# Second layer of a fused cross-attention and FFN kernel: residual and result in one PSUM bank a batch, softmax sums applied by diagonal products

## The diff under test

The weighed values are now added in PSUM to a residual that TensorE has put there: for each batch one bank (of three in turn) takes first x3 through a product with the identity, then the probabilities times the values, and then the bias and the linear product, so that the result comes out of the same bank. The inverse sums of the softmax are no longer applied on VectorE: ScalarE makes two diagonal matrices of them, and the turn of the probabilities becomes a product with these diagonals. The statistics and the normalisation of x4 read the bank. The bias is one product of a row of ones with the bias row, where ScalarE copied it before. Ten contexts are made ahead of the cycles, where it was seven; their keys go through the bank that later holds the turned quantised rows, and the six later ones share the bank of the turned context. The order of the steps in a cycle changes on all engines, and the linear product of a batch comes one cycle later. Core of the diff:

```diff
         v_bank = ps("c_v_ps", [P, 512])
         v_ps = v_bank[0:CTX, 0:D]
-        g_bank = ps("c_g_ps", [P, 512])
-        g_ps = g_bank[:, 0:KC * CTX].rearrange("p (k c) -> p k c", k=KC)
+        xdT_bank = ps("c_xdT_ps", [P, 512])
+        xdT_ps = xdT_bank[:].rearrange("p (u k n) -> p u k n", u=2, k=KC)
+
+
+        early_g_ps = xdT_bank[:, 0:KC * CTX].rearrange("p (k c) -> p k c", k=KC)
+        late_g_ps = ctxT_bank[:, 256:256 + KC * CTX].rearrange("p (k c) -> p k c", k=KC)
         zp_ps = ps("c_zp_ps", [P, 512])
         z_ps = zp_ps[:, 0:2 * CTX].rearrange("p (u c) -> p u c", u=2)
         pT_ps = zp_ps[0:CTX, 256:512].rearrange("p (u n) -> p u n", u=2)
-        o_ps = ps("c_o_ps", T2)
-        xdT_ps = ps("c_xdT_ps", [P, 2, KC, P])
-        f_ps = ps("c_f_ps", T2)
+
+        f_ps = [ps(f"c_f_ps{i}", T2) for i in range(RING)]
 
         s_acc_in = [sem(f"c_acc{i}_loaded") for i in range(RING)]
...
-        CYCLES = range(-3, B + 3)
-
-
-
-        EARLY = 7
+        CYCLES = range(-4, B + 4)
+
+
+
...
                 load_x2(n)
+            for n in range(CTX_RING, CTX_RING + 2):
+                load_context(n)
             for s, value in past["added"]:
                 sp.wait_ge(s, value)
             for n in range(RING):
                 load_acc(n)
-            for n in range(CTX_RING, B):
+            for n in range(CTX_RING + 2, B):
                 load_context(n)
-            for c in CYCLES:
+            for c in range(-5, B + 4):
                 if exists(c - 2):
                     sp.wait_ge(s_o, c - 1)
                     sp.dma_start(rows(out, c - 2), o[c % 2][:]).then_inc(s_ost[c % 2], 16)
-                if exists(c + 5) and c + 5 >= RING:
-                    load_acc(c + 5)
+                if RING <= c + 5 < B:
                     load_x2(c + 5)
+                if RING <= c + 8 < B:
+                    load_acc(c + 8)
...
             pool.memset(tie[:], TIE * FP8_DOWN).then_inc(s_tie, 1)
+            pool.memset(ones[:], 1.0).then_inc(s_tie, 1)
             for c in CYCLES:
-                scale_back(c - 2)
-                inverse_std(N4, c - 1, s_xn4)
-                inverse_std(N3, c + 1, s_xn3)
+                inverse_std(NA, c + 3, s_x3)
+                inverse_std(N3, c + 2, s_xn3)
                 to_blocks(c - 1)
-                inverse_std(NA, c + 3, s_x3)
+                inverse_std(N4, c, s_xn4)
+                scale_back(c - 1)
...
                 dve.wait_ge(s_x2_in[n % RING], loaded(n))
+                ge(dve, s_o_p, n - 2)
...
             def stats_x4(n):
                 if not exists(n):
                     return
-                dve.wait_ge(s_x4, n + 1)
-                stats(N4, x4[n % 2], n)
+                dve.wait_ge(s_o_p, n + 1)
+                stats(N4, f_ps[n % RING], n)
...
-            def attended(n):
-                if not exists(n):
-                    return
-                i = n % 2
+            def inverse_sums(n):
+                if not exists(n):
+                    return
                 dve.wait_ge(s_e, n + 1)
-                dve.reciprocal(rs[i][:], psum_[i][:]).then_inc(s_rs, 1)
-                dve.wait_ge(s_rs, n + 1)
-                dve.wait_ge(s_o_p, n + 1)
-                ge(dve, s_f_p, n - 1)
-                ge(dve, s_xn4, n - 1)
-                for u in range(2):
-                    j = dve.scalar_tensor_tensor(out=x4[i][:, u, :], in0=o_ps[:, u, :],
-                                                 scalar=rs[i][:, u:u + 1], in1=x3[n % RING][:, u, :],
-                                                 op0=ALU.mult, op1=ALU.add)
-                j.then_inc(s_x4, 1)
+                ge(dve, s_dg, n - 1)
+                dve.reciprocal(rs[n % 2][:], psum_[n % 2][:]).then_inc(s_rs, 1)
...
             for c in CYCLES:
                 bounded(c)
-                stats_acc(c + 3)
                 residual(c + 2)
+                inverse_sums(c)
+                stats_x3(c + 2)
+                centre(c + 3)
                 scales(c - 1)
-                stats_x3(c + 2)
-                attended(c)
+                stats_acc(c + 4)
                 stats_x4(c)
-                centre(c + 3)
...
-                normalise(N4, xn4, x4, n, s_xn4)
+                normalise(N4, xn4, f_ps, n, s_xn4)
...
+            def diagonals(n):
+
+                if not exists(n):
+                    return
+                act.wait_ge(s_rs, n + 1)
+                ge(act, s_pT_p, n - 1)
+                for u in range(2):
+                    j = act.activation(dg[n % 2][:, u, :], ident[:], ACT.Identity,
+                                       scale=rs[n % 2][:, u:u + 1])
+                j.then_inc(s_dg, 1)
...
-                act.copy(o[n % 2][:], f_ps[:]).then_inc(s_o, 1)
-
-            def lay_bias(n):
-                if not exists(n):
-                    return
-                if n == 0:
-                    act.wait_ge(second["s_vec"], 32)
-                    act.wait_ge(s_fb, 1)
-                ge(act, s_o, n)
-                act.copy(f_ps[:], fb[:].unsqueeze(1).broadcast_to(T2)).then_inc(s_fb, 1)
+                act.copy(o[n % 2][:], f_ps[n % RING][:]).then_inc(s_o, 1)
 
...
             for c in CYCLES:
-                n = c + EARLY
-                exps(c)
-                normalise_x4(c - 1)
-                if late(n + 2):
-                    keep_keys(n + 2)
-                keep_probsT(c)
+                exps(c - 1)
+                normalise_x4(c - 2)
+                diagonals(c - 1)
+                keep_result(c - 4)
+                if EARLY < c + 11 < B:
+                    keep_context(c + 11)
+                keep_probsT(c - 1)
+                keep_xdT(c - 3)
+                keep_xnT(c)
                 normalise_x3(c + 1)
-                keep_result(c - 2)
-                lay_bias(c - 1)
-                if late(n + 3) and n + 3 > EARLY:
-                    keep_context(n + 3)
-                round_blocks(c - 1)
-                keep_xnT(c + 1)
-                if late(n + 1):
-                    keep_values(n + 1)
-                keep_xdT(c - 1)
+                if late(c + 11):
+                    keep_keys(c + 11)
+                round_blocks(c - 2)
+                if late(c + 11):
+                    keep_values(c + 11)
...
+                if n == 0:
+                    pe.wait_ge(s_g, EARLY)
                 pe.wait_ge(s_xd, n + 1)
...
             def start_result(n):
                 if not exists(n):
                     return
-
-                pe.wait_ge(s_x4, n + 1)
-                pe.wait_ge(s_fb, n + 2)
-                pe.matmul(f_ps[:].rearrange("p u d -> p (u d)"), ident[:],
-                          x4[n % 2][:].rearrange("p u d -> p (u d)"),
+                pe.wait_ge(s_x3, n + 1)
+                ge(pe, s_o, n - 2)
+                pe.matmul(f_ps[n % RING][:].rearrange("p u d -> p (u d)"), ident[:],
+                          x3[n % RING][:].rearrange("p u d -> p (u d)"),
+                          start=True, stop=False, skip_group_check=True)
+
+            def linear(n):
+                if not exists(n):
+                    return
+                if n == 0:
+                    pe.wait_ge(second["s_vec"], 32)
+                    pe.wait_ge(s_tie, 2)
+                pe.wait_ge(s_xdT, n + 1)
+                pe.matmul(f_ps[n % RING][:], ones[0:1, :],
+                          fb[0:1, :].unsqueeze(1).broadcast_to([1, 2, D]),
                           start=False, stop=False, skip_group_check=True)
-
-            def linear(n):
-                if not exists(n):
-                    return
-                pe.wait_ge(s_xdT, n + 1)
                 for u in range(2):
                     for k in range(KC):
-                        j = pe.matmul(f_ps[:, u, :], xdT[n % 2][:, u, k, :], wdT[:, k, :],
+                        j = pe.matmul(f_ps[n % RING][:, u, :], xdT[n % 2][:, u, k, :], wdT[:, k, :],
                                       start=False, stop=(k == KC - 1), skip_group_check=True)
                 j.then_inc(s_f_p, 1)
...
+                if n > EARLY:
+                    pe.wait_ge(s_g, n)
...
-                ge(pe, s_g, n)
+                if not late(n):
+                    ge(pe, s_g, n)
+                at = late_g_ps if late(n) else early_g_ps
                 for m in range(KC):
                     for k in range(KC):
-                        j = pe.matmul(g_ps[:, m, :], wkq[:, k, m * P:(m + 1) * P],
+                        j = pe.matmul(at[:, m, :], wkq[:, k, m * P:(m + 1) * P],
                                       ctxT[n % 2][:, k, :], start=(k == 0), stop=(k == KC - 1))
...
-                pe.wait_ge(s_e, n + 1)
+                pe.wait_ge(s_dg, n + 1)
                 ge(pe, s_pT, n)
                 for u in range(2):
-                    j = pe.transpose(pT_ps[:, u, :], pr[n % 2][:, u, :], ident[:])
+                    j = pe.matmul(pT_ps[:, u, :], pr[n % 2][:, u, :], dg[n % 2][:, u, :],
```

(65 more changed lines are left out.)

## What the kernel has to compute

```python
# layer 1 (x: output of layer 0, with the experts' layer norm added)
x = x + L1_xattn(layernorm(x), ctx, ctx, mask, Wq, Wk, Wv)   # ctx: 16 x 120 x 256
x = x + L1_ffn(layernorm(x), weight, bias)

def L1_xattn(q, k, v, mask, Wq, Wk, Wv):
    Z = (q @ Wq) @ (k @ Wk).T / sqrt(256)
    Z = where(mask == 0, -1e9, Z)
    return softmax(Z) @ (v @ Wv)

def L1_ffn(x, weight, bias):
    xq, xs = mx_quantize(x)        # blocks of 32, scale = max|block| / 7.5, fp6 grid
    wq, ws = mx_quantize(weight)
    return (xq * xs) @ (wq * ws).T + bias
```

## Where the time went without the edit

| | |
|---|---|
| time, median of 3 runs | 982.86 us (lowest 981.51) |
| profiled execution, its own time | 978.48 us |
| its span | 976.7 us |
| TensorE matmuls busy | 928.6 us (95%) |
| TensorE weight loads busy | 794.6 us (81%) |
| VectorE busy | 530.4 us (54%) |
| ScalarE busy | 518.9 us (53%) |
| GpSimd busy | 492.9 us (50%) |
| granted TensorE clock | 0.998 of full speed |

### Its profile

One profiled execution on the slowest core, in us unless ns is written; L12 is line 12 of the kernel. 1 busy time (PEld: TensorE's weight loads), 2 busy tenths in 40 slices (PEclk: granted clock), 3 DMA queues, 4 the chain that ended last, 5 costly groups with the idle time before them and its releaser, 6 DMA issues. The chain is left out here.

```text
span 976.7 us, 22054 instructions
## 1 busy us (share of the span) xinstructions
PE 928.6 (95%) x7133; PEld 794.6 (81%) x7133; DVE 530.4 (54%) x1300; ACT 518.9 (53%) x1310; POOL 492.9 (50%) x659
## 2 busy tenths in 40 slices
PE   5999999999989999999999999999999999899785
PEld 4777777777758998999999999999999998676553
DVE  2788898889874442542232232322322323899972
ACT  3777877777754743333333333333333333588774
POOL 2444344666653176855454343344444432577763
PEclk9999999999999999999999999999999999999999
DMA  5234454454533475434333222122222227433301
GB/s 168 91 121 151 137 171 137 101 163 149 157 110 105 125 145 73 37 50 54 56 50 44 45 33 37 31 34 44 34 36 42 33 48 188 127 98 98 98 34 44
DMA packets 86128, 85.39 MB, mean 87 GB/s; under 512 B 19297, under 2 KB 81185, under 8 KB 85889
## 3 DMA queue, kind: packets, MB, share of 16 engines
q1 hardware_dynamic: 70336, 65.28, 23.0%
q0 software_dynamic: 15680, 18.69, 13.2%
HBM read 52.54 MB, written 31.39 MB: 86 GB/s over the span
## 5 line engine op out<-in xcount | busy, mean ns | idle before, releaser
L1751 ACT ACTIVATE b_hiddenT<-b_H,b_b 128x128 f32<-128x128 f32 x568 | 161.9, 368 | 318.6 <-PE b_H L1581 318.5
L1581 PEld LDWEIGHTS b_H<-b_rowsT,b_w 128*128 128x128 f32 x2272 | 264.8, 192 | 4.7 <-issue 1.0
L1581 PE MATMUL b_H<-b_rowsT,b_w 128*128 128x128 f32 x2272 | 265.5, 275 | 0.4 <-issue 0.4
L1602 PE MATMUL b_Y<-w_sb,b_hiddenT 128*128 x1136 | 257.3, 380 | 1.3 <-issue 0.7
L1519 POOL DMA_INDIRECT ffn_rows<-b_y,b_slots x71 | 139.4, 1964 | 196.1 <-DVE b_y L1686 117.2
L1602 PEld LDWEIGHTS b_Y<-w_sb,b_hiddenT 128*128 128x128 f32 x1136 | 210.6, 190 | 27.7 <-issue 2.1
L1682 DVE TENSOR_TENSOR b_y<-b_Y,b_b 128x256 f32<-128x256 f32 x71 | 30.2, 425 | 299.2 <-PE b_Y L1602 294.2
L1669 DVE COPY b_w<-w_sb 128x2048 f32 x71 | 87.9, 1238 | 36.1 <-issue 29.1
L1508 POOL DMA_INDIRECT b_rows<-xn_rows,b_slots x71 | 76.1, 1071 | 49.2 <-PE b_xT L1570 29.7
L1243 ACT COPY a_probsT<-a_T 120x512 f32<-120x512 f32 x128 | 74.8, 584 | 47.4 <-PE a_T L939 41.0
L423 POOL DMA_INDIRECT buckets<-r_pay,r_place x64 | 66.8, 1043 | 45.7 <-DVE r_pay L373 20.4
(11 more groups left out here) (232 smaller groups left out, 1290.2 us busy)
## 6 DMA issues: line engine op xcount, KB each, us to landing
w_sb<-in_L_ffn_W SPq DMA_DIRECT2D x32, 512.0 KB, 4.8
x_rows<-a_x SPq DMA_DIRECT2D x32, 128.0 KB
xn_rows<-a_xn SPq DMA_DIRECT2D x32, 128.0 KB, 2.9
shared_rows<-a_shared SPq DMA_DIRECT2D x32, 128.0 KB, 4.6
b_spare<-shared_rows SPq DMA_DIRECT2D x16, 256.0 KB, 3.5
ffn_rows<-b_spare SPq DMA_DIRECT2D x16, 256.0 KB
c_x<-x_rows SPq DMA_DIRECT2D x16, 256.0 KB, 3.1
c_acc<-ffn_rows SPq DMA_DIRECT2D x16, 256.0 KB, 2.9
```

Source lines behind the costliest of these rows:

```text
L1581: j = pe.matmul(H_ps[i][:, c * P:(c + 1) * P], w1c[i][:, k * HID + c * P:k * HID + (c + 1) * P], xT[:, k * P:(k + 1) * P], start=(k == 0), ...
L1602: j = pe.matmul(y_ps[i][:, 0:D], hT[i][:, c * P:(c + 1) * P], w2_sb[:, bass.ds(e * (HB * D) + c * D, D)], start=(c == 0), stop=(c == HB - 1))
L1751: j = act.activation(hT[i][:, c * P:(c + 1) * P], H_ps[i][:, c * P:(c + 1) * P], ACT.Gelu, bias=b1c[i][:, c:c + 1])
```

## Timing with the edit

The edit hardly moved the run time (+0.45%).

The changed kernel took 983.59 us, the median of 30 runs, against 979.05 us for the kernel before, now also over 30 runs: a ratio of 1.0045 with a 95% interval of 1.0028 to 1.0062. It is slower by a little under half a per cent. A second series, 9 runs of the changed kernel and 14 of the one before, gave 980.08 against 975.95 us, a ratio of 1.0055 (1.0032 to 1.0079). All ratios are taken over the fast executions, so they differ a little from the quotients of the medians.

What follows compares the result with a forecast made beforehand. It put a loop of scores, bound, exponentials and turn at 7.4 us a batch, with TensorE at about 7.35. Terms summed to -1 to +1 us; -2 was taken from 982.86, giving 981 us, range 973 to 990.

Steps and rivals of the forecast that it cites:

- Only two cycles with a late context meet the linear product: Second layer's start: two of six late contexts meet it, 8.9 us each (7.6 plus 1.3) against 7.7, costing 2.4 us.
- the two ahead of them save 1: Second layer's start: the two cycles ahead of those where late contexts meet the linear product save 1 us.
- The first probabilities come about 3 us later: Second layer's start: ten contexts first, then context ten ahead of the first rows, delay the first probabilities about 3 us.
- The steady cycle falls from 7.7 to 7.4 us: Late batches of the second layer: eleven save about 0.3 us each, 3.5 us.
- The loop that the prediction put at the same length: Steady cycle: scores, bound, exponentials, turn and TensorE's work until the next scores, put at 7.4 us a batch.
- The strongest way to slower: VectorE's statistics from PSUM, normalisation and diagonals in sequence, nothing hidden: 8.2 us a batch, kernel about 990 us.
- The drain keeps its chain: End of the second layer: the drain's chain stays as it was; no size was given.
- The sum is about -1 to +1 us: Whole kernel: net of the terms, with -2 us then taken from 982.86 us.
- TensorE's added product: Each batch: one more TensorE product as wide as the start, up to 1.1 us, an estimate called on the high side.
- the term for the late contexts: Second layer's start: two cycles meeting the linear product cost 2.4 us, two cycles ahead of them save 1.

## Looking back

### Why the prediction was wrong

The forecast was 981 us, slightly faster than before. The measured time, 983.59 us, lies inside the range of 973 to 990, but the kernel got slower, by 0.45%, so the direction was wrong.

**The main cause is a copy in the wrong place of ScalarE's order.** For each context made within the cycles, ScalarE copies the values out of PSUM at the end of its cycle, ahead of the next batch's exponentials. In the two cycles that also hold a linear product, TensorE makes those values only after the linear product of an older batch. Everything behind the copy waits: in the first of the two ScalarE 2.86 us for the values and VectorE 4.22 us for the sums. TensorE waited 7.7 us for the diagonals over five cycles. With only that copy moved behind the diagonals 2.2 us of this stayed, the layer got 6.2 us shorter up to the turn of the last batch, and the kernel took 975.99 us against 980.64 for the kernel before, a ratio of 0.9963 (0.9939 to 0.9987), where the changed kernel has 1.0045 (1.0028 to 1.0062).

Point by point:

- *Only two cycles with a late context meet the linear product, at 8.9 us each, which costs 2.4 us; the two ahead of them save 1.* This is the step that failed. The two cycles took 10.75 and 10.85 us, 5.6 us more than the same two before, and the two ahead of them lost 1.1 us. The 8.9 us was TensorE's work alone. It was right as that: with the copy moved the cycles took 8.96 and 8.65 us. The prediction traced the waits of the steady cycle and never asked what else, in the cycles with a late context, stands in ScalarE's order ahead of the exponentials.
- *The first probabilities come about 3 us later.* 4.5 us were measured: 2.0 us to the first turn of rows and 2.5 us from there to the first turn of probabilities. Moving the copy gave 0.9 us of it back.
- *The steady cycle falls from 7.7 to 7.4 us and saves 3.5 us over eleven batches.* The direction was right and the size too small: the cycle fell to 6.98 us, which saved 8.6 us. TensorE's work was put at 7.35 us from its busy time, which counts the ends of products that overlap the next one; from start to start, the products with all of the added work fit in 6.98 us. The loop that the prediction put at the same length, through scores, bound, exponentials and turn, isn't the one that closes, though it has only about 0.2 us to spare.
- *The strongest way to slower: statistics of x4, normalisation and diagonals follow one another in the loop, 8.2 us a batch.* The chain was named rightly, and it does set the steady cycle, but at 6.98 us: without the bias product, which takes TensorE 1.05 us, the cycle stayed at 6.98 us, and the turn of the probabilities waited for the diagonals in each of ten cycles. That is still shorter than the 7.7 us before, so the slowness didn't come from there.
- *The drain keeps its chain.* True at full clock, about 18.4 us (an estimate, put together from the full-clock parts of two traces) against 18.96. But TensorE's granted clock fell in it, to 1.2 GHz, for 15 us in one trace and about 4 us in another, which cost 5.0 and 1.4 us. The prediction had no term for that.
- *The sum is about -1 to +1 us, and -2 is taken.* The terms as stated add up to +3 +2.4 -1 -3.5 = +0.9 us. The forecast was faster only through the choice of -2, with TensorE's added product said to be on the high side. That product took 1.05 to 1.12 us, as put; what was too high was TensorE's total.

At full clock the parts add up to +4.5 +1.1 +5.6 -8.6 -0.5, about +2 us. That the term for the late contexts, 5.3 us short, didn't show as more is in part luck: the steady cycle gained 5.1 us more than was put. The measured difference of the medians is 4.5 us. The rest is of the size that the lower clock costs in the traces, and the executions point the same way. In the second series those with a mean clock of 0.995 or more took 977.98 us (five) against 975.86 (thirteen of the kernel before), 2.1 us longer, where all of them differ by 4.1. In the first, nine of 32 executions of the changed kernel had such a clock and a median of 981.8 us, and the 17 at 0.992 or less 987.3. That is a sorting of executions, and no experiment shows it: with the drain's waits filled no run had a mean clock under 0.995, yet the ratio was 1.0033 (1.0007 to 1.006), since the fillers took about 1.6 us and the clock, in the one trace, fell ahead of the drain instead.

That the kernel makes ten contexts ahead, and not seven, was no loss: with seven the changed kernel took 997.29 us against 980.64, with five long cycles of 10.8 us in place of two.

### What to carry to other kernels

In a pipeline of engines with fixed orders, check each kind of cycle by itself, the ones with extra work above all: for every step ask what stands ahead of it in its own engine's order, and when the engine that releases that gets to it. A copy whose result is needed much later must not stand ahead of the step that the next cycle waits for. And an engine that is busy all the time isn't for that reason the limit: here a loop through four engines took as long as TensorE's work, and taking 1.05 us off TensorE alone brought nothing in the steady cycles. Follow the loop round once, and at each step look for the input that arrives last, before work is cut.

### What the runs showed of the hardware

- A product with one row of weights and of moving data (1x512, the bias) took 1.12 us, no less than one with all 128 rows of the same width (1.10 us), and its weight loads 0.29 us against 0.30. The Trainium skill, page "TensorE: Matmul & The Clock Gate", "Step-by-step: what each phase is for", says that loading weights goes by their columns and not by their rows, and that streaming goes by the columns of the moving data alone; the trace agrees.
- The granted clock fell to its lower level, 1.2 GHz, with no long pause of TensorE ahead of it. In the profiled execution of the changed kernel TensorE had waited 0.79 and 0.67 us with a short turn in between before the clock went from 1.00 to 0.50, and eight instructions of the linear product went from 1.99 to 3.78 us. Each of the five traces of the changed kernel and its variants in which the waits of the drain aren't filled has such a fall in the drain, not always at the same place. With products put into the waits the drain ran at 1.00. In the kernel before TensorE waited up to 1.39 us at a time in its drain, and its one profile shows 1.00 through all its products. Two executions of the same kernel lost 5.0 and 1.4 us. The same page, "What's actually happening", says that the clock is set by how busy TensorE has been recently; "What you observe" adds that the change to full speed after a start comes at a time that varies from run to run. Here it is the fall that varied.
